# Routing of a mixture of experts: gates made once behind the last tile, shorter and re-placed tile lists

## The diff under test

The seven gate operations of each chunk are replaced by seven operations on all chunks, behind the last tile; the exponentials and the second maximum are kept for that in buffers of their own. A list takes 18 operations (17 for the last) where it took up to 33: the prefix sum is a product with a triangle and one reduction, and counts are kept in rows, not in tiles. The second list is made at the head of round ten instead of at its end; the third, made in one go in tile 2, is cut into four parts, in tiles 3, 5, 7 and 9. Constants for it are prepared ahead of the rounds.

```diff
+            def gates_vector():
+
+                ga, gb = gates5[:, 0, :], gates5[:, 1, :]
+                link(nc.vector.tensor_reduce(total5, chosen5, AX, ALU.add))
+                link(nc.vector.reciprocal(total5, total5))
+                link(nc.vector.tensor_tensor(gb, gb, total5, ALU.mult))
+                link(nc.vector.scalar_tensor_tensor(share5, gb, 1e-9, total5, ALU.add, ALU.add))
+                link(nc.vector.reciprocal(share5, share5))
+                link(nc.vector.tensor_tensor(ga, total5, share5, ALU.mult))
+                nc.vector.tensor_tensor(gb, gb, share5, ALU.mult).then_inc(S("gates5"), 1)
+                dve.wait_ge(*when("gates5", 1))
...
+            def tiles_counted(g):
+
+                (_, chunks, t0, t1), last = STAGES[g], g == len(STAGES) - 1
+                link(nc.vector.tensor_tensor(full5, base5[chunks % 2][0:1, :], ceil5 if last else floor5, ALU.subtract))
+                link(nc.vector.tensor_scalar(full5, full5, WHOLE, None, ALU.add))
+                link(nc.vector.scalar_tensor_tensor(full5, full5, -WHOLE, done5[g % 2][:, 0:E], ALU.add, ALU.subtract))
+                sums = route[0:1, 0:E * E].rearrange("p (t e) -> p t e", e=E)
+                link(nc.vector.tensor_tensor(sums, tri5, full5.unsqueeze(1).broadcast_to([1, E, E]), ALU.mult))
+                link(nc.vector.tensor_reduce(cum5[:, 1:E + 1], sums, AX, ALU.add))
+                if not last:
+                    link(nc.vector.tensor_scalar(cum5[:, 1:E + 1], cum5[:, 1:E + 1], float(SLOTS * (t1 - t0)), None,
+                                                 ALU.min))
...
+            def tiles_taken(g):
...
+            def tiles_placed(g):
...
+            def tiles_named(g):
...
             def tiles_listed(g):
...
+                tiles_counted(g)
+                tiles_taken(g)
+                tiles_placed(g)
+                tiles_named(g)
...
+            link(nc.vector.memset(exp5[:, 0:1], 0.0))
+            link(nc.vector.memset(cum5, 0.0))
...
+            link(nc.vector.tensor_tensor(tri5, iota5.unsqueeze(2).broadcast_to([1, E, E]),
+                                         iota5.unsqueeze(1).broadcast_to([1, E, E]), ALU.is_ge))
+            link(nc.vector.tensor_scalar(first5t, mats[0:1, M["iota"], 0:NB], float(SLOTS), None, ALU.mult))
+            link(nc.vector.tensor_scalar(floor5, vec("cap0", E)[0:1, :], (SLOTS - 1) / 2.0, None, ALU.add))
+            link(nc.vector.tensor_scalar(ceil5, vec("cap0", E)[0:1, :], -(SLOTS - 1) / 2.0, None, ALU.add))
...
             for k in range(1, NCH + 3):
+                if k == NCH + 2:
+                    tiles_listed(1)
                 if within(k - 3):
                     a5_vector(k - 3)
...
                     index5(k - 3)
-                    gates_of(k - 3)
...
-                for g in range(len(STAGES) - 1):
-                    if k - 3 == STAGES[g][1]:
-                        tiles_listed(g)
+                if k - 3 == STAGES[0][1]:
+                    tiles_listed(0)
...
-                    if t == 2 and k == 0:
-                        tiles_listed(len(STAGES) - 1)
+                    if k == 0 and t == 3:
+                        tiles_counted(2)
+                    if k == 0 and t == 5:
+                        tiles_taken(2)
+                    if k == 0 and t == 7:
+                        tiles_placed(2)
+                    if k == 0 and t == 9:
+                        tiles_named(2)
...
             sum5(NT - 1, (NT - 1) % 2)
+            gates_vector()
```

More of the change, by code:

```diff
@@ L48 @@
 POOL_FROM = 14
+WHOLE = 1.5 * SLOTS * 2.0 ** 23
 L3_CENTRED = [2, 3, 7, 4, 3, 4, 7, 7]
@@ L490, in network @@
         NB = (NT + 1) // ROUND
-        exp5, rows5f, pack5 = route[0:1, 320:360], route[0:1, 360:400], route[0:1, 400:420]
+        exp5, rows5f, pack5 = route[0:1, 320:362], route[0:1, 362:402], route[0:1, 402:422]
         done5 = [route[0:1, 424 + 16 * i:433 + 16 * i] for i in range(2)]
-        full5, cum5a, cum5b, delta5 = (route[0:1, 456 + 8 * i:464 + 8 * i] for i in range(4))
+        full5, delta5, floor5, ceil5 = (route[0:1, 456 + 8 * i:464 + 8 * i] for i in range(4))
+        cum5 = route[0:1, 488:497]
         big16 = big[:, :].bitcast(F16)
@@ L512, in network, with e5 @@
         gates5 = small[:, 0:128].rearrange("p (k n) -> p k n", k=2)
-        lg5, e5, work5, one5a, one5b, prod5 = (small[:, 128 + 64 * i:192 + 64 * i].rearrange("p (n e) -> p n e", e=E)
-                                               for i in range(6))
-        max5, sum5s, best5, slot5 = (small[:, 512 + 8 * i:520 + 8 * i] for i in range(4))
+        lg5, work5, one5a, one5b, prod5 = (small[:, 128 + 64 * i:192 + 64 * i].rearrange("p (n e) -> p n e", e=E)
+                                           for i in range(5))
+        chosen5 = T1[:, 0:512].rearrange("p (n e) -> p n e", e=E)
+        total5, share5 = T1[:, 1792:1856], T1[:, 1856:1920]
+        def e5(c):
+            return chosen5[:, 8 * c:8 * c + 8]
+        max5, best5, slot5 = (small[:, 512 + 8 * i:520 + 8 * i] for i in range(3))
         base5 = [small[:, 544 + 8 * i:552 + 8 * i] for i in range(2)]
         sel16 = small[:, 560:592].bitcast(F16)
+        tri5 = small[0:1, 728:728 + E * E].rearrange("p (t e) -> p t e", e=E)
+        first5t = small[0:1, 792:792 + NB]
         rows5t = small[0:1, 880:880 + 2 * NB].bitcast(I32)
@@ L527, in network @@
         HI5 = [s16[:, o + SLOTS * (2 + i):o + SLOTS * (3 + i)] for i in range(3)]
-        LO5 = [T1[:, 512 + 256 * i:768 + 256 * i].bitcast(F16) for i in range(3)]
+        LO5 = [T1[:, 1024 + 256 * i:1280 + 256 * i].bitcast(F16) for i in range(3)]
         S5 = [T3[:, SLOTS * i:SLOTS * i + SLOTS] for i in range(3)]
         H5 = [T3[:, SLOTS * (3 + i):SLOTS * (4 + i)] for i in range(3)]
-        Y5 = [T1[:, 256 * i:256 * i + 256].rearrange("p (i c) -> p i c", c=C) for i in range(2)]
+        Y5 = [T1[:, 512 + 256 * i:768 + 256 * i].rearrange("p (i c) -> p i c", c=C) for i in range(2)]
         HID = [stage[:, 256 * i:256 * i + 256] for i in range(4)]
@@ L1285, in kept5 @@
                 link(nc.vector.tensor_reduce(max5, lg5, AX, ALU.max))
-                nc.vector.tensor_tensor(e5, lg5, spread(max5), ALU.subtract).then_inc(S4("r5_in"), 1)
+                nc.vector.tensor_tensor(e5(c), lg5, spread(max5), ALU.subtract).then_inc(S4("r5_in"), 1)
                 dve.wait_ge(*chunk("r5_in", c))
@@ L1297, in second5 @@
                 dve.wait_ge(*chunk("r5_exp", c))
-                link(nc.vector.scalar_tensor_tensor(work5, one5a, -4.0, e5, ALU.mult, ALU.add))
-                link(nc.vector.tensor_reduce(max5, work5, AX, ALU.max))
-                link(nc.vector.tensor_tensor(one5b, work5, spread(max5), ALU.is_ge))
+                most = gates5[:, 1, 8 * c:8 * c + 8]
+                link(nc.vector.scalar_tensor_tensor(work5, one5a, -4.0, e5(c), ALU.mult, ALU.add))
+                link(nc.vector.tensor_reduce(most, work5, AX, ALU.max))
+                link(nc.vector.tensor_tensor(one5b, work5, spread(most), ALU.is_ge))
                 link(nc.vector.tensor_tensor(one5b, one5b, rank5, ALU.mult))
@@ L1338, in within @@
             def within(c):
                 return 0 <= c < NCH
-            def tiles_listed(g):
[L1343 to L1386, removed]
@@ new lines, in tables5 @@
+            def tables5(g):
+                n = STAGES[g][3] - STAGES[g][2]
+                return [route[0:1, 160 * i:160 * i + n * E].rearrange("p (t e) -> p t e", e=E) for i in range(2)]
+            def tiles_taken(g):
+                before, after = done5[g % 2], done5[(g + 1) % 2]
+                n, (reached, _) = STAGES[g][3] - STAGES[g][2], tables5(g)
+                link(nc.vector.tensor_tensor(full5, cum5[:, 1:E + 1], cum5[:, 0:E], ALU.subtract))
+                link(nc.vector.tensor_tensor(after[:, 0:E], before[:, 0:E], full5, ALU.add))
+                link(nc.vector.scalar_tensor_tensor(delta5, before[:, 1:E + 1], float(CAP), after[:, 0:E],
+                                                    ALU.add, ALU.subtract))
+                link(nc.vector.tensor_tensor(reached, first5t[:, 0:n].unsqueeze(2).broadcast_to([1, n, E]),
+                                             cum5[:, 1:E + 1].unsqueeze(1).broadcast_to([1, n, E]), ALU.is_ge))
@@ new lines, in tiles_placed @@
+            def tiles_placed(g):
+                t0, t1 = STAGES[g][2:]
+                n, at, (reached, moved) = t1 - t0, slice(t0, t1), tables5(g)
+                link(nc.vector.tensor_tensor(moved, reached, delta5.unsqueeze(1).broadcast_to([1, n, E]), ALU.mult))
+                link(nc.vector.tensor_reduce(rows5f[:, at], moved, AX, ALU.add))
+                link(nc.vector.scalar_tensor_tensor(rows5f[:, at], first5t[:, 0:n], done5[g % 2][:, 0:1], rows5f[:, at],
+                                                    ALU.add, ALU.add))
+                nc.vector.tensor_copy(rows5t[:, at], rows5f[:, at]).then_inc(S("tiles5"), 1)
@@ new lines, in tiles_named @@
+            def tiles_named(g):
```

(16 more changed lines are left out.)

## The program it belongs to

```python
flat = x.reshape(-1, C)
logits = flat @ router_w.T
probs = jax.nn.softmax(logits, axis=-1)
topk_probs, topk_idx = jax.lax.top_k(probs, TOP_K)
topk_probs = topk_probs / (jnp.sum(topk_probs, axis=-1, keepdims=True) + 1e-09)
...
h = jax.nn.silu(h1) * h3
y = jnp.einsum('neh,ech->nec', h, w2)
out = jnp.einsum('ne,nec->nc', gates, y)
```

## The kernel as it stood

| what | before |
| --- | --- |
| median of 3 runs (lowest, highest) | 1060.11 us (1059.74, 1060.39) |
| the profiled execution: time, span | 1061.99 us, 1060.1 us |
| busy share of the span: TensorE, VectorE, ScalarE, GpSimd | 86%, 80%, 65%, 62% |
| granted TensorE clock, 560 to 656 us, 656 to 700, 700 to 720, 760 to 800 | 0.98, 0.63, 0.88, 1.00 |
| VectorE busy, 560 to 656 us, 760 to 800 | 80.90 of 96 us, 39.25 of 40 us |
| first matmul of the tile stage | at 698.88 us |

### Its profile

How to read it: one execution, slowest core, us unless ns; L and a number is a source line. 1 busy time by engine, 2 the same in 40 slices (tenths; PEclk the granted TensorE clock), 3 DMA queues, 4 the chain that set the end, 5 groups by cost and what they waited for, 6 DMA issues and landing times.

```text
span 1060.1 us, 21283 instructions
## 1 busy us (share of the span) xinstructions
PE 913.6 (86%) x6566; PEld 519.8 (49%) x6566; DVE 843.4 (80%) x1776; ACT 692.4 (65%) x1286; POOL 658.9 (62%) x739
## 2 busy tenths in 40 slices
PE   4969999996999999688898887677999999999970
PEld 3445555552444665244445454344555565556540
DVE  7885676667885884677768878788999999999976
ACT  0865555554546563655676665256999999999975
POOL 2955555551677862557712777765777788888880
PEclk9979999998999999879999999678999999999995
DMA  5000000002000320000110000121111111111106
GB/s 233 1 2 2 1 2 2 2 2 75 1 1 29 107 58 25 0 1 2 53 43 9 25 26 26 36 69 34 40 42 46 36 33 34 37 33 34 33 24 240
DMA packets 25664, 39.59 MB, mean 37 GB/s; under 512 B 6420, under 2 KB 14488, under 8 KB 25304
## 3 DMA queue, kind: packets, MB, share of 16 engines
q1 hardware_dynamic: 16472, 28.86, 8.5%
q0 software_dynamic: 9088, 9.39, 2.7%
HBM read 24.76 MB, written 13.47 MB: 36 GB/s over the span
## 4 chain that ended last, share of the span: by engine, by line
PE 54%; DVE 17%; POOL 12%; issue 8%; ACT 6%; DMA 1%; POOLq 0%; SPq 0%; DVEq 0%; ACTq 0%
PE bank L2429 10%; PE bank L1885 6%; POOL results L788 6%; PE bank L2402 6%; PE bank L1896 3%; PE bank L1887 3%; PE bank L1962 3%; POOL stage L747 2%; PE bank L1910 2%; POOL slots L765 2%; DVE T L874 1%; PE bank L1979 1%; PE bank L1913 1%; PE bank L2004 1%; PE bank L2191 1%
## 5 line engine op out<-in xcount | busy, mean ns | idle before, releaser
L2429 PE MATMUL bank<-stage,big 128*128 128x512 f16 (+1 forms) x858 | 226.6, 384 | 6.8 <-issue 3.1
L788 POOL DMA_INDIRECT results<-T,small x156 | 177.7, 1139 | 57.8 <-issue 34.6
L765 POOL DMA_INDIRECT slots<-T,index x128 | 126.7, 989 | 78.9 <-DVE index L1324 41.1
L1803 ACT ACTIVATE T<-bank 128x512 f32<-128x512 f32 x234 | 139.4, 596 | 28.4 <-PE bank L2429 21.4
L1785 ACT ACTIVATE stage<-T 128x512 f16<-128x512 f32 x234 | 146.4, 626 | 6.6 <-DVE T L1454 5.3
L1454 DVE TENSOR_TENSOR T<-bank,T 128x512 f32<-128x512 f32 x195 | 134.1, 688 | 5.2 <-ACT T L1803 1.1
L1471 DVE TENSOR_TENSOR T<-T,stage 128x512 f16<-128x512 f32 x170 | 117.7, 692 | 1.2
L2429 PEld LDWEIGHTS bank<-stage,big 128*128 (+1 forms) x858 | 78.2, 101 | 59.3 <-issue 18.0
L1528 ACT ACTIVATE stage<-stage 128x512 f32<-128x512 f32 x64 | 40.3, 630 | 78.6 <-DVE stage L899 78.6
L2402 PE MATMUL bank<-l2w,stage 128*128 (+1 forms) x936 | 91.0, 220 | 0.1
L2402 PEld LDWEIGHTS bank<-l2w,T 128*128 128x128 f16 x780 | 54.0, 98 | 70.7 <-issue 47.1
(11 more groups left out here) (394 smaller groups left out, 2104.2 us busy)
## 6 DMA issues: line engine op xcount, KB each, us to landing
stage<-slots SPq DMA_DIRECT2D x39, 130.0 KB, 2.1
stage<-in_w3l SPq DMA_DIRECT2D x8, 373.0 KB, 3.0
stage<-in_w1l SPq DMA_DIRECT2D x8, 320.0 KB, 2.9
results<-T,small POOLq DMA_INDIRECT x156
T<-in_xw SPq DMA_DIRECT2D x4, 512.0 KB, 6.9
X<-in_xi SPq DMA_DIRECT2D x1, 2048.0 KB, 14.8
slots<-T,index POOLq DMA_INDIRECT x128, 2.2
X<-results SPq DMA_DIRECT2D x8, 256.0 KB, 5.8
```

The source lines that it names most:

```text
L765: pool.indirect_dma_start(slots_d, bass.IndirectOffsetOnAxis(ap=index[:, k, n:n + 1], axis=0), rows5[:, n * RW:(n + 1) * RW], None).then_i ...
L788: pool.indirect_dma_start(results_d, bass.IndirectOffsetOnAxis(ap=IDS[t % 4][:, i:i + 1], axis=0), Y5[t % 2][:, i, :], None).then_inc(S(f" ...
L1803: nc.scalar.activation(S5[q][to], bank[q][r, :], ACT.Silu).then_inc(S("silu5"), 1)
L2429: mm = nc.tensor.matmul(to[0:m, :], big16[:, bass.ds(e * UPW + o, m)], XT[s], start=(v % 2 == 0), stop=(v % 2 == 1))
```

## Expected

VectorE, working back to back, was taken to bound the routing rounds; gains 8.5 + 2.3 + 0.7 - 1 + 1.6 = 12.1 us, less perhaps 0.6 for margins, gave 1048.6 us, 1044 to 1054 in 8 cases of 10.

## On the chip

New time over old: 0.9865, so faster.

The changed kernel took 1046.72 us (1045.93 to 1047.46, 4 runs) beside 1059.92 us (1059.06 to 1060.39, 4 runs) for the kernel before: a ratio of 0.9865 with a 95% interval of 0.9837 to 0.9893, or 13.2 us less. The profiled execution took 1045.93 us and its span is 1044.1 us.

The account below looks back on a forecast made before the run.

Parts of the forecast that it names:

- The gates in the rounds: VectorE in routing rounds three to eight: removing 1.53 us of gate operations saves 1.4 us, six times, 8.5 us.
- The first and second list: On VectorE: the first, 6.0 us, becomes some 3.7, saving 2.3; the second falls into idle time, saving 0.7.
- The setup: Six new setup operations for the lists, put at a cost of about 1 us.
- The third list: In the tile stage: 5.6 us become about 3.9 over four tiles; VectorE has no gap there, gain 1.6.
- the margins of GpSimd and of the first tile's rows: At the tile stage's start: GpSimd must follow and first rows be ready near 688; cost perhaps 0.6 us.
- The rival: GpSimd's sends, no earlier, hold the tile stage; setup delays them 1 us, four pieces slow VectorE: 1063 us; slower 0.02.

## Looking back

### Why the prediction was right

**The outcome and its main cause.** The forecast was 1048.6 us, 1044 to 1054; the kernel took 1046.72. The main cause is the seven gate operations that left the routing rounds. With them alone moved behind the last tile the kernel took 1050.67 us beside 1059.0, and an undisturbed round fell from 17.32 to 15.78 us, while with the lists alone changed it took 1055.01 us and the rounds stayed at 17.3. Measured in the traces from the same instant, the first clearing of the list's buffers ahead of the rounds, the gates bring 8.4 us up to the last tile and the lists 4.8, together 13.2 beside the change's 12.9.

**The gates in the rounds: right, sized a little low.** The step said that VectorE drives the round, so that 1.53 us of work are worth 1.4 us of it, since one consumer can move only partly and the wait behind it absorbs that. A new wait of 0.65 us did appear ahead of that consumer and the old one of 1.34 us shrank to 0.61; the round lost the whole 1.53. Six of them make 9.2 us, not 8.5 (and six times 1.4 is 8.4). With the gates alone moved the last chunk's indices came 10.6 us sooner; the rest is mostly that the kernel before had lost some 2 us in two rounds at a mean granted clock of 0.94 and 0.97, and this one only some 0.9. The lost 2 us can't be credited to the gates: the kernel with the lists alone changed, whose gates also stood in the rounds, had four rounds at full clock and then one of 18.65 us at 0.84, and the kernel with the gates alone moved had one of 16.72 us at 0.90.

**The operations themselves.** On VectorE a product on 8 elements of a partition took 0.17 us, on 64 elements 0.23 and on 512 elements 0.69, so one set of seven operations on all tokens takes 2.9 us (1014.05 to 1016.95) where eight sets took 12.2. The Trainium skill, in "VectorE: DVE Perf Modes", section "The TRN2 errata", gives an fp32 `tensor_tensor` sum of N elements (N + 151)/0.96 ns, as measured at 512 and 2048 elements; carried down to 8 and 64 elements as an estimate, it makes 0.166 and 0.224 us, and 0.691 at 512. The trace agrees at all three sizes. The new place cost nothing: the operation that uses the gates waited another 7.14 us for its rows.

**The first and second list: right in the main.** The first list was to save 2.3 us and took 3.69 us instead of 6.03. The step had counted 32 operations at 0.19 us; the trace has 28 at 0.215, and the new 18 took 0.205 each. The second was to fall into idle time; it ends 0.92 us before VectorE is wanted. But the 0.7 us by which it was to stop holding up the first tile are not seen: the sum that ends tile 0 came 18.9 us behind the last indices, 18.7 before. The setup was put at about 1 us; from the clearing of the buffers to the first attention product of the rounds it was 1.5 us more in the changed kernel and 0.6 in two of its variants, and GpSimd's first send came 1.5 us later by the same measure.

**The third list: the direction right, the size wrong.** The step held that the tiles stand while the list is made and that VectorE has no gap in them, so that 5.6 us become 3.9 wherever the list stands, and it counted a gain of 1.6. In the kernel before the list did cost its whole length: the sums that end tiles 0 and 1 stood 5.8 us further apart than the 8.14 us of a tile. Of the four parts only about 2.8 us showed in these sums. With the lists alone changed, the stretch from the last indices to the last sum became 3.3 us shorter, twice the forecast. With the list put back whole into tile 2 it took 3.79 us, all of it seen, and the last sum came 1.4 us later.

**What was given back: the term mis-sized.** The forecast allowed 0.6 us for the margins of GpSimd and of the first tile's rows. The first tile indeed lost only some 0.25 us (2.56 us from the last indices to its first matmul, 2.31 before). But the third tile's rows were late, since GpSimd frees their buffer only behind its sends, and 3.2 us went there: the sums of tiles 0 and 1 stood 11.4 us apart, where they stood 8.1 apart once GpSimd read the row numbers of the first two tiles earlier. So from the last indices on the change gained just 0.1 us.

**The rival: held off, but near.** That GpSimd's sends would hold the whole stage was named as the way to 1063 us. They did not stop the gain, because before the change GpSimd had waited 16.0 us for results between its first send and tile 14. After it, 1.7 us are left. From tile 14 on GpSimd makes one of the low halves itself; from its first send to the first of these it took 253.5 us before and 239.2 after; the 14.3 us between them, less the 1.5 us by which its first send came later, are 12.8, which is nearly the whole gain of 12.9. When the row numbers of the first two tiles were read earlier and the late rows were thus cured, 3.3 us were won up to tile 13, and all but 0.8 were lost at tile 14, where TensorE then waited 3.22 us for GpSimd instead of 0.70. GpSimd waited for no result in that run and still took 239.3 us, and its first send had stood 0.9 us sooner, which is all that was left. So the late rows cost the change little in the end: GpSimd would have taken that back, and up to tile 14 it now sets the pace, as the rival had said.

**The total: near in part by luck.** The terms up to the last indices made 9.8 us (8.5 + 2.3 - 1) and the traces show 12.8, of which some 2 us are the rounds that the kernel before had lost at the lower clock, on which nobody had counted. The terms behind them made 1.7 us (0.7 + 1.6 - 0.6) and the traces show 0.1. The misses had opposite signs. That VectorE set the rounds is shown; that the sum came so near is not all to its credit.

### What to carry to other kernels

Look for work on the engine that drives a loop whose result is wanted only much later: it can be moved behind the loop, and there one set of operations on everything costs a fraction of many small sets, if each of them is mostly a fixed cost. Before making a stage shorter, add up the waits of the engines beside it; the sum (here GpSimd's 16.0 us, of which 14.3 went) is about what can be won before they set the pace, as far as this one kernel shows. And find out which later loads wait for a place in that queue, since they do not move with the rest.

### What the runs showed of the hardware

A row send of GpSimd took 0.97 us, and the next began 1.27 us after it, with 0.30 us between them charged to nothing that the profile shows; in the changed kernel 135 of the 154 distances between neighbouring sends and results up to tile 14 were 1.26 to 1.29 us. A reciprocal of 64 elements of a partition on VectorE took 0.55 us, where a product took 0.23; of 8 elements 0.20 and 0.17. Some rounds lost about 1 us at a lower mean granted clock (0.84 to 0.97 where the others had 1.00), in which round differing from kernel to kernel, so that a difference of 1 or 2 us in one trace need not be the edit's.
